# Where the weight casts of an attention and gated-FFN layer are stored: all in the first tile, or part of them in the second

### What is the reference?

```python
xn = layernorm(x)                                  # x: [32, 2048, 1024] f32
q, k = l2norm(xn @ Wq.T), l2norm(xn @ Wk.T)        # 16 heads of 64
v = xn @ Wv.T
p = softmax(q @ k.T + alibi, over 0 <= key - query < 128)
s = (p @ v) @ Wo.T
gate = xn @ (w_gate / 127).T                       # int32 weights, hidden 3072
up   = xn @ (w_up / 127).T
y = (silu(gate) * up) @ (w_down / 127).T
out = x + s * silu(y)
```

### Which lines change?

The down weights and the halves 24 to 47 of gate/up (`LATE = HCN = 24`) are cast from the input in tile 0 and again in tile 1, and stored to the scratch only in tile 1. The second block of the q weights is cast into HID[:, 0:4096] right behind the first one, ahead of the first eight gate/up casts; the gate of half 0 then waits until that block has been read and stored. The two blocks of the o weights are cast in the order 0, 1. The waits of TensorE, SyncE and GpSimd are renumbered to match.

```diff
-                return WA[2 - 2 * eh][:, :]
+                return WA[2][:, :] if eh == 0 else HID[:, 0:4096]
...
# TensorE: gate/up halves, down blocks
                 if g == 0:
                     t.wait_ge(gu_cast[j % 8], 16 * (j // 8 + 1))
+                elif g == 1 and j >= LATE:
+                    t.wait_ge(gu_cast[j % 8], 16 * (j // 8 + 4))
...
-                    if g == 0:
+                    if g < 2:
                         t.wait_ge(wd_cast[d % 4], 16 * (d // 4 + 1))
...
# VectorE: gate of half 0 in tile 0
+                    elif hc == 0:
+                        v.wait_ge(pj_done, pj_n("q", 0, 1, 3) + 1)
+                        v.wait_ge(wa_st["wq", 1], 16)
...
# SyncE: refill, tile 0 list, tile 1 list
                     j = i % HALVES
+                    if HALVES + LATE <= i < 2 * HALVES:
+                        store_gu(j)
+                        continue
...
             store_wa("q", 0)
+            store_wa("q", 1)
             for j in range(8):
                 store_gu(j)
-            store_wa("q", 1)
+            store_wa("o", 0)
             store_wa("o", 1)
-            store_wa("o", 0)
-            for j in range(8, HALVES):
+            for j in range(8, LATE):
                 store_gu(j)
-                if j == 31:
-                    for d in range(4):
-                        store_wd(d)
...
             refill(8)
-            for d in range(4, 12):
-                store_wd(d)
...
-                for j in range(4):
-                    load_wd(g, j)
+                if g > 1:
+                    for j in range(4):
+                        load_wd(g, j)
...
                 refill(4)
-                for j in range(4, 12):
-                    load_wd(g, j)
+                if g == 1:
+                    for j in range(12):
+                        store_wd(j)
+                else:
+                    for j in range(4, 12):
+                        load_wd(g, j)
...
# GpSimd: casts
             cast_wa("q", 0)
+            cast_wa("q", 1)
             for j in range(8):
-                cast_gu(j)
+                cast_gu(0, j)
...
                                  ).then_inc(xe_ld, 16)
+                    if g == 1:
+                        for j in range(LATE, HALVES):
+                            cast_gu(1, j)
+                            if j == 31:
+                                for d in range(4):
+                                    cast_wd(1, d)
                     if g + 3 < NTILES:
                         load_x(g + 3)
+                    if g == 1:
+                        for d in range(4, 12):
+                            cast_wd(1, d)
```

More of the change, by code:

```diff
@@ L104 @@
 HALVES = 2 * HCN
+LATE = HCN
 def build_nc():
@@ L282, in ffn_half @@
                     t.wait_ge(gu_cast[j % 8], 16 * (j // 8 + 1))
+                elif g == 1 and j >= LATE:
+                    t.wait_ge(gu_cast[j % 8], 16 * (j // 8 + 4))
+                elif g == 1:
+                    t.wait_ge(gu_ld[j % 8], 16 * (j // 8 + 1))
                 else:
-                    t.wait_ge(gu_ld[i_ld % 8], 16 * (i_ld // 8 - 5))
+                    t.wait_ge(gu_ld[j % 8], 16 * (i_ld // 8 - 8))
                 take(b)
@@ L374, in down @@
                         t.wait_ge(hid_done, HCN * g + 4 * j + 4)
-                    if g == 0:
+                    if g < 2:
                         t.wait_ge(wd_cast[d % 4], 16 * (d // 4 + 1))
                     else:
-                        t.wait_ge(wd_ld[d % 4], 16 * (d // 4 - 2))
+                        t.wait_ge(wd_ld[d % 4], 16 * (d // 4 - 5))
                     w = wd_slot(d)
@@ L782, in store_gu @@
             def store_gu(j):
-                s.wait_ge(gu_cast[j % 8], 16 * (j // 8 + 1))
+                s.wait_ge(gu_cast[j % 8], 16 * (j // 8 + (1 if j < LATE else 4)))
                 s.dma_start(wT[("wg", "wu")[j % 2]][j // 2], WGU[j % 8][:, :]
@@ L787, in store_wd @@
             def store_wd(j):
-                s.wait_ge(wd_cast[j % 4], 16 * (j // 4 + 1))
+                s.wait_ge(wd_cast[j % 4], 16 * (j // 4 + 4))
                 s.dma_start(wT["wd"][j], wd_slot(j)).then_inc(wd_st[j % 4], 16)
@@ L801, in refill @@
                     j = i % HALVES
+                    if HALVES + LATE <= i < 2 * HALVES:
+                        store_gu(j)
+                        continue
                     if i < HALVES + 8:
+                        s.wait_ge(gu_st[i % 8], 16 * (LATE // 8))
+                    if 2 * HALVES <= i < 2 * HALVES + 8:
                         s.wait_ge(gu_st[i % 8], 16 * (HALVES // 8))
@@ L814, in load_wd @@
                         projected("q", g, 0)
-                if d < 16:
+                if d < 28:
                     s.wait_ge(wd_st[d % 4], 48)
@@ L894, in cast_wa, with cast_gu @@
                              ).then_inc(wa_cast["w" + kind, eh], 16)
-            def cast_gu(j):
-                if j >= 8:
-                    gp.wait_ge(up_done if j % 2 else ga_done, (j - 8) // 2 + 1)
+            def cast_gu(g, j):
+                i = HALVES * g + j
+                if i >= 8:
+                    gp.wait_ge(up_done if j % 2 else ga_done, (i - 8) // 2 + 1)
+                if g == 0 and 8 <= j < LATE + 8:
+                    gp.wait_ge(gu_st[j % 8], 16 * (j // 8))
+                if g == 1 and j >= LATE + 8:
                     gp.wait_ge(gu_st[j % 8], 16 * (j // 8))
@@ L901, in cast_gu, with cast_wd @@
                              ).then_inc(gu_cast[j % 8], 16)
-            def cast_wd(j):
-                if j in (2, 3):
+            def cast_wd(g, j):
+                d = 12 * g + j
+                if g == 0 and j in (2, 3):
                     gp.wait_ge(pj_done, pj_n("q", 0, 0, 3) + 1)
                     gp.wait_ge(wa_st["wq", 0], 16)
-                if j >= 4:
-                    gp.wait_ge(dn_done, j - 3)
+                if g == 1 and j in (2, 3):
+                    gp.wait_ge(pj_done, pj_n("k", 2, 1, 3) + 1)
+                if d >= 4:
+                    gp.wait_ge(dn_done, d - 3)
+                if g == 1 and j >= 4:
                     gp.wait_ge(wd_st[j % 4], 16 * (j // 4))
@@ L916, in gp_program @@
             cast_wa("q", 0)
+            cast_wa("q", 1)
             for j in range(8):
-                cast_gu(j)
+                cast_gu(0, j)
             gp.wait_ge(pj_done, pj_n("v", 1, 0, 3) + 1)
             gp.wait_ge(wa_st["wv", 0], 16)
-            cast_wa("q", 1)
+            cast_wa("o", 0)
             gp.wait_ge(pj_done, pj_n("v", 1, 1, 3) + 1)
@@ L924, in gp_program @@
             cast_wa("o", 1)
-            gp.wait_ge(pj_done, pj_n("q", 0, 1, 3) + 1)
-            gp.wait_ge(wa_st["wq", 1], 16)
-            cast_wa("o", 0)
             for j in range(8, HALVES):
-                cast_gu(j)
+                cast_gu(0, j)
                 if j == 31:
                     for d in range(4):
-                        cast_wd(d)
+                        cast_wd(0, d)
             load_x(3)
             for d in range(4, 12):
-                cast_wd(d)
+                cast_wd(0, d)
             for g in range(NTILES):
```

### What did one profiled run look like?

One profiled execution on the slowest core, in us unless ns is written; L12 is line 12 of the kernel. 1 busy time (PEld: TensorE's weight loads), 2 busy tenths in 40 slices (PEclk: granted clock), 3 DMA queues, 4 the chain that ended last, 5 costly groups with the idle time before them and its releaser, 6 DMA issues.

```text
span 3255.0 us, 58202 instructions; the slowest of 8 cores (3241.4 to 3255.0 us)
## 1 busy us (share of the span) xinstructions
PE 3150.6 (97%) x19328; PEld 1524.4 (47%) x19328; DVE 1578.2 (48%) x2884; ACT 1198.2 (37%) x2111; POOL 127.3 (4%) x228
## 2 busy tenths in 40 slices
PE   6887999999999999999999999999999999999998
PEld 3333444444444444444444444444444444445453
DVE  3541645536365453644546365453644536355453
ACT  3431533424243242533425344242433425334241
POOL 1110000000000000000000000000000000000000
PEclk9898999999999999999999999999999999999999
DMA  9999655465554745546455554645546455454443
GB/s 221 213 210 251 189 159 185 136 197 176 163 173 139 230 140 175 198 139 200 139 194 179 165 175 139 223 144 181 191 128 216 139 180 186 140 177 138 157 161 94
DMA packets 193725, 564.82 MB, mean 174 GB/s; under 512 B 21152, under 2 KB 21152, under 8 KB 176544
## 3 DMA queue, kind: packets, MB, share of 16 engines
q1 hardware_dynamic: 158624, 441.55, 43.4%
q0 software_dynamic: 34816, 119.55, 13.8%
HBM read 527.47 MB, written 60.82 MB: 181 GB/s over the span
## 4 chain that ended last, share of the span: by engine, by line
PE 92%; DMA 7%; issue 0%; DVE 0%; ACT 0%; POOL 0%; DVEq 0%; POOLq 0%; ACTq 0%; SPq 0%
PE psB L288 40%; PE psA L256 19%; PE psB L383 10%; PE psA L383 9%; PE psA L359 7%; PE psA L314 2%; PE psA L333 2%; PE psA L270 2%; DMA WGU<-wg 2%; DMA HID<-wk 1%; DMA WD<-wd 1%; DMA WA<-wq 1%; PE psA L344 1%; PE psB L238 1%; DMA wgT_s<-WGU 1%
## 5 line engine op out<-in xcount | busy, mean ns | idle before, releaser
L288 PE MATMUL psB<-XN,WGU 128*128 128x512 bf16 x6144 | 1391.2, 380 | 14.8 <-DMA WGU<-wg 14.6
L288 PEld LDWEIGHTS psB<-XN,WGU 128*128 128x128 bf16 x6144 | 582.9, 98 | 687.6 <-issue 18.0
L256 PE MATMUL psA<-WA,XN 128*128 128x512 bf16 x2944 | 649.8, 382 | 26.0 <-DMA WA<-wq 15.7
L665 DVE SCALAR_TENSOR_TENSOR HID<-TH,psB 128x512 bf16<-128x512 f32 x384 | 264.1, 688 | 579.3 <-ACT TH L500 573.2
L256 PEld LDWEIGHTS psA<-WA,XN 128*128 128x128 bf16 x2944 | 288.0, 98 | 382.6 <-issue 46.3
L500 ACT ACTIVATE TH<-psB 128x512 f32<-128x512 f32 x384 | 232.1, 604 | 601.7 <-PE psB L288 601.3
L656 DVE TENSOR_TENSOR HID<-psB,HID 128x512 bf16<-128x512 f32 x384 | 264.8, 689 | 219.3 <-PE psB L288 204.6
L513 ACT ACTIVATE PT<-psA 128x512 bf16<-128x512 f32 x496 | 256.0, 603 | 95.0 <-PE psA L314 94.8
L383 PE MATMUL psA<-WD,HID 128*128 128x512 bf16 x1024 | 230.1, 381 | 13.9 <-DMA WD<-wd 10.9
L459 ACT ACTIVATE SQ<-psA 128x512 f32<-128x512 f32 x256 | 152.2, 595 | 235.0 <-PE psA L256 209.8
L359 PE MATMUL psA<-WA,AOF 128*128 128x512 bf16 x1024 | 231.4, 379 | 0.0
(11 more groups left out here) (57 smaller groups left out, 1993.1 us busy)
## 6 DMA issues: line engine op xcount, KB each, us to landing
WGU<-wgT_s SPq DMA_DIRECT2D x360, 256.0 KB, 2.8
WGU<-wuT_s SPq DMA_DIRECT2D x360, 256.0 KB, 2.7
WD<-wdT_s SPq DMA_DIRECT2D x90, 512.0 KB, 5.7
WA<-wdT_s SPq DMA_DIRECT2D x90, 512.0 KB, 4.9
out<-XE POOLq DMA_DIRECT2D x128, 256.0 KB, 4.0
WA<-wqT_s SPq DMA_DIRECT2D x30, 1024.0 KB, 5.6
XE<-x POOLq DMA_DIRECT2D x15, 2048.0 KB, 13.8
WA<-woT_s SPq DMA_DIRECT2D x30, 1024.0 KB, 5.1
```

What stands on the lines that cost most here:

```text
L256: i = t.matmul(bank(tc), XN[g % 2][:, 512 * dc + 128 * tc:512 * dc + 128 * tc + 128], w[:, 512 * dc:512 * dc + 512], start=(dc == 0), stop ...
L288: i = t.matmul(bank(b), w[:, 128 * dc:128 * dc + 128], XN[g % 2][:, 512 * dc:512 * dc + 512], start=(dc == 0), stop=(dc == DCN - 1))
L665: v.scalar_tensor_tensor(hid, TH[:, o:o + 512], 1.0, bank(4 + hc % 2), ALU.add, ALU.mult).then_inc(gt_done, 1)
```

### How long did it take before?

| what | value |
|---|---|
| time, median of 3 runs | 3261.14 us (3256.88 to 3265.83) |
| profiled execution: time, span of its slowest core | 3256.86 us, 3255.0 us |
| TensorE matmul busy | 3150.6 us (97%) |
| VectorE, ScalarE busy | 48%, 37% |
| TensorE idle, most of it while waiting for DMA casts | 20.0 us for the first x, then 15.7 (q), 14.6 (gate), 10.9 and 9.8 (down) |
| DMA share, 0 to 60, 120 to 180, 240 to 300 us | 0.96, 1.04, 0.97 |
| DMA share, 350 to 400, 400 to 450, 450 to 500 us | 0.55, 0.37, 0.67 |
| granted TensorE clock, 240 to 300, 400 to 450 us | 0.90, 1.00 |

### What was predicted before the run?

The prediction took the DMA engines to bound the kernel in the first tile. It summed 3261 us less 45 us gained in the first tile plus 27 us cost in the second to about 3243 us, range 3220 to 3264 us.

### What happened to the run time?

The kernel needs nearly the same time, 0.28% more.

The kernel with the change takes 3270.64 us (median) where the kernel before takes 3260.99 us on the same chips: a ratio of 1.0028, 95% interval 1.0018 to 1.0038, so about 9 us slower. The ratio is of undisturbed executions alone, the medians are of all.

What follows compares the result with a forecast made beforehand.

Steps and rivals of the forecast that it cites:

- the DMA engines bound the first tile: First tile: queues busy 98% of the first 350 us, TensorE stopping four times for casts, about 60 us lost against the second tile.
- the gain in the first tile: First tile: about 45 us won of the 60 us it loses against the second tile.
- The removed stores: First tile: stores of 24 gate/up halves and 12 down blocks taken out, 12.6 MB, about 38 us of DMA.
- Some 15 us: First tile: the part of the 60 us loss expected to remain, mainly in the down projection, its casts no faster than its matmuls.
- the early q cast: First tile, q projection: second q cast no longer waits behind eight gate/up casts, so most of the 15.67 us stop goes.
- The stop at half 32: First tile, gate/up: 12.82 us stop, not singled out; the 15 us expected to remain were put mainly in the down projection.
- The cost in the second tile: Second tile: about 27 us, 5 us at the gate/up casts and about 22 us at stops from down casts and stores.
- all new work falls late in the tile: Second tile: DMA engines idle about 45% of it, 90 us, but all new work falls behind its sixteenth half.
- The added DMA work: Second tile: 12.6 MB of loads become casts and the same 12.6 MB are stored, about 38 + 40 us of DMA.
- The forecast's rival: Second tile: gate/up casts stop TensorE several times, about 12 us each, costing some 55 us, giving 3272 us; slower by over 0.3%: 0.14.

### Why was the prediction wrong?

Main cause of the outcome: the second tile pays 29.7 us for casting and storing what it used to load, and the first tile wins only 20.1 us for it, because two of its four stops stay (12.41 and 12.14 us). The difference, 9.5 us at the start of the third tile, is the loss of about 9 us that the ratio of 1.0028 gives. With the down weights alone treated this way the second tile pays 15.5 us, half as much; with the gate/up casts moved to its first half, and the first down casts out of their way, it pays 14.7 us (210.9 us, before 196.2 us).

- That the DMA engines bound the first tile was right: in the kernel after their share is 0.98 or more in every 10 us from 20 to 220 us, and in the kernel before it is 0.98 of the first 350 us.
- **The step that failed is the gain in the first tile: about 45 of its 60 us were forecast, 20.1 us were won.** The removed stores were priced as DMA time (38 us) and taken off the tile as a whole. With the 24 gate/up stores alone put back (19 us by that price) the second tile started only 5.2 us later (same chip). The removed stores all come from half 24 on, and two of the four stops, at the q projection and at half 32 (the 33rd of the 48 gate/up halves), fall due before most of that time is saved. They measured 15.67 and 12.82 us before and 12.41 and 12.14 us after. Some 15 us were forecast to remain, mainly in the down projection; there the stops of 10.89 and 9.77 us became one of 3.82 us, and what remained stood at the two earlier stops. Much of the other saved DMA time lies unused: the engines are 39 to 78% busy from 220 to 250 us, where the share was 0.99 before.
- Part of the time saved ahead of half 32 was filled again. SyncE works through its list in order, and without the stores the 2 MB load of x for the residual went out at 169 us, not at 249 us. Up to 207 us, the end of that stop, the DMA engines moved 43.73 MB, before 44.49 MB, although the stores of 8 gate/up halves and 4 down blocks (4.2 MB) that the kernel before issues by then were gone. What this load costs by itself was not run.
- That the early q cast would remove most of the first stop was wrong. In the kernel before VectorE had waited beside it for the EB table to 86 us and freed the first PSUM bank only 4.8 us before the cast landed; with the change it waits to 90.5 us. With that wait moved behind the q norms the stop went, but the first tile ended only 1.5 us sooner than on the same chip without the move: with the DMA engines full, small stops for the gate/up casts and a longer one at half 32 took the rest.
- The stop at half 32 was taken to go with the removed stores. What makes it is the DMA work that stands ahead of that half's cast. With four down casts of 512 KB issued behind the last gate/up cast instead, they ran in the idle stretch, the stop went, and the tile ended 11.1 us sooner (same chip). With these casts left in place, but 16 stores taken from ahead of the half and the x load moved behind it, the stop also fell to 0 to 4 us; then the stop in the down projection grew to 8 to 11 us. No run joined the move of the down casts with that of the q norms.
- The cost in the second tile was forecast at 27 us and measured 29.7 us: the DMA engines full behind its middle, and stops in the down projection, as forecast. By the place of the stops the split fits as well (6.2 us at gate/up for 5, 21.0 us in the down projection for 22). By what the parts cost it does not: the down weights alone cost 15.5 us, which leaves about 14 us for the gate/up part where the change puts it. That the two errors cancel is luck.
- The forecast's reason for the cost, that all new work falls late in the tile, holds up in numbers. The added DMA work was priced at 78 us; in the kernel before the engines were idle for about 52 us of the 108 us in which the work falls (share 0.52) and for 34 us of the 88 us ahead of it (share 0.61). An estimate from these figures is 26 us too much. It is no full account: with the down weights alone half of the 78 us would have fitted, yet 15.5 us were lost, with the engines 0.40 busy from 390 to 450 us and 1.01 from there to 515 us.
- Within the full stretch the order of the lists hardly matters: on one chip the second tile took 225.3 us with its order untouched, 225.3 us with the down casts later and 223.7 us with their first four stores earlier, the last two with one stop shorter and another longer. The Trainium skill, "DMA: Bandwidth & Descriptors", section "Issuing engines are not separate DMA queues", says that DMAs issued by different engines run on the same 16 DMA engines and interleave. The trace agrees: from 390 to 450 us the casts of GpSimd and the stores and loads of SyncE together keep them at 1.06. So moving these stores from one place of the full stretch to another won 1.6 us at most, while moving the gate/up casts into the idle part ahead of it, and the down casts out of their way, won 15 us.
- The forecast's rival, that the gate/up casts of the second tile stop TensorE several times for about 12 us, did not come about: there was one such stop, of 6.2 us. That its 3272 us (its terms add up to 3271) lies near the measured 3270.64 us is chance. The kernel was slower because the gain was too small, not because the cost was too large.

What stays open: the gate/up part by itself was not run, its 14 us are a difference. The down part's 15 us were not reduced by any run; its first four stores were moved forward only where the DMA engines were full, and not in the kernels with idle DMA time ahead of the down projection, so whether their place costs there is not shown.

### What carries over to other kernels?

DMA work taken out of a full stretch pays only for waits that come due after the point where it is taken out; set each stop beside the place of the removed transfers in the issue order before adding their time up, and see what moves forward in the list in their place. Before work is moved into idle DMA time, see where in the stage that idle time lies and whether the slots let the work be issued there: here only some 52 of the 86 idle microseconds lay where the added 78 us of work fell. When a stop names one transfer, look for a second wait that ends within a few microseconds of it (here 4.8 us), since removing the first shows only the second.

### What did the runs show of the hardware that was not expected?

The cast DMAs are as dear as they looked, and the prices held within 7% when the stores went: from 0 to 350 us the software queue moved 33.56 MB in 57.8% of the time (about 166 GB/s of what lands, before about 162) and the hardware queue 35.95 MB in 33.2% (about 309 GB/s, before about 331). Full here means a share of 0.98 to 1.08 at very different rates, 144 to 337 GB/s over 10 us, so the rate says less than the share on whether there is room. After a stop TensorE pays again: in the stretch from 200 to 210 us the granted clock is 0.50, the lower of its two levels (1.2 and 2.4 GHz), behind 12.14 us in which it ran no matmul, and the next 8 matmuls take 3.57 us where 8 take 1.89 us at full clock.
